# Four PSUM banks instead of five for the sums of a column scan

## The chip, the cores and the metric

The kernel runs on all 8 cores of one Trainium2 chip, each on its own half image, with no exchange between cores. The time is the device time of the slowest core in microseconds, as a median of runs. A core has TensorE (PE; PEld is its weight load), VectorE (DVE), ScalarE (ACT), GpSimd (POOL) and SyncE (SP).

## The reference

Three gated normalisations of a (4, 1024, 32, 32) tensor come first (the change does not touch them), then a scan over the 32 columns, forward and back, in which each column is made from the one before it:

```python
Wc = conv_w[:, :, 0, 4]

def step(prev, x_i):
    y = jnp.einsum('oc,nch->noh', Wc, prev) + conv_b[None, :, None]
    y = jnp.where(y >= 0, y, prelu_a * y)
    cur = y + x_i
    return (cur, cur)

_, fwd_rest = jax.lax.scan(step, x[0], x[1:])
fl = jnp.concatenate([x[0:1], fwd_rest], axis=0)
_, bwd_rest = jax.lax.scan(step, fl[-1], fl[:-1], reverse=True)
```

## The kernel before

A core holds 16 rows of one image, with its 1024 channels as 8 tiles of 128 partitions. The scan has 62 steps (31 forward, 31 back). In a step the 1024 x 1024 weights meet one column of 1024 channels by 16 rows. For precision each weight is a sum of two fp16 numbers (w_hi, w_lo) and each value of the column a sum of three bf16 parts; the three parts lie side by side, so that a product streams 3 x 16 = 48 columns and VectorE adds the three results afterwards. A step has 8 output tiles x 8 input tiles x 2 = 128 such products, and the biases.

The input tiles come in three groups, GROUPS: tiles 0 to 2, 3 to 5, 6 and 7. The output tiles lie in five PSUM banks, BANKS: tile 0; 1 and 2; 3; 4 and 5; 6 and 7. A unit of work of TensorE is one bank with one input group. UNITS gives the order of units within a step, with None for the bias of a bank, a product over the three parts of all tiles of the bank (48 columns for one tile, 96 for two), which also starts the bank's sum. The first bias of a step waits for banks_read. The first unit that uses input group j waits for parts_ready[j]. The last product of a bank counts up bank_done.

VectorE does 17 operations in a step, in the order written out at the end of the kernel:

- summed(i, q) waits for bank q and adds its three parts into y (TENSOR_REDUCE, line 1169);
- rectified(i, q), "bent" below, makes the leaky maximum of group q (L1178) once its y is there;
- added(i, q) adds the normed column (L1201) and so gives the first part of the next column's group q; the one of group 0 also waits for ScalarE's copy of the column before (carried);
- second_part(i, q) and third_part(i, q) take the remainders (TENSOR_TENSOR, L1153); the third counts up parts_ready[q], for which TensorE's next step waits.

Each operation of VectorE that reads what another of VectorE wrote waits for a semaphore of that one. ScalarE copies each new column away (L596, L598), GpSimd adds the skip in the second half, SyncE stores four columns at a time. TensorE runs the first two steps written out and 30 turns of a loop of two steps; the other engines' programs are written out.

Of the kernel before, what the change touches and what calls it, by code (L numbers as in the profile page):

```python
# [6 lines left out]
def gated_norm_and_column_scan_kernel(nc, x_own, x_other, w_t, gate_params, conv_bias, prelu_slope, out_cols):  # L7
# [14 lines left out]
    P, CT, COLS, ROWS = x_own.shape  # L22
# [31 lines left out]

    BANKS = (slice(0, 1), slice(1, 3), slice(3, 4), slice(4, 6), slice(6, 8))
    GROUPS = (slice(0, 3), slice(3, 6), slice(6, 8))
    LAST_BANK = (1, 3, 4)
    PARTS = 3  # L60


    UNITS = ((0, None), (1, None), (2, None), (2, 0), (3, None), (3, 0), (1, 0), (0, 0), (0, 1), (4, None), (1, 1),
             (0, 2), (1, 2), (2, 1), (2, 2), (3, 1), (3, 2), (4, 1), (4, 2), (4, 0))

# [7 lines left out]
    with ctx:  # L75
        def sb(name, shape, dt=fp32):
            return ctx.enter_context(nc.sbuf_tensor(name, shape, dt))

        def pb(name, shape, dt=fp32):
            return ctx.enter_context(nc.psum_tensor(name, shape, dt))  # L80

        def sem(name):
            return ctx.enter_context(nc.semaphore(name))
# [8 lines left out]
        w_hi = sb("w_hi", [P, CT, C], fp16)  # L92
        w_lo = sb("w_lo", [P, CT, C], fp16)
# [13 lines left out]
        bias_parts = sb("bias_parts", [P, P], bf16)  # L107
        bias_places = sb("bias_places", [P, CT, PARTS, ROWS], bf16)
# [31 lines left out]
        unit = tmp("unit", [P, N, NSTAT, CT])  # L140
# [35 lines left out]
        pulled = tmp("pulled", [P, N, CT])  # L176


        ps_out = [pb(f"ps_out{q}", [P, 512]) for q in range(len(BANKS))]
        ps_sums = [ps_out[r][:, 0:SUMMED] for r in range(2)]  # L180
        ps_values = pb("ps_values", [P, 2 * 512])
        ps_group = ps_out[3]
# [69 lines left out]
        parts_ready = [sem(f"parts_ready{j}") for j in range(len(GROUPS))]  # L252
# [40 lines left out]
        upper = now[:, :, :, :, :].rearrange("p b c s r -> p (b c s r)").bitcast(bf16)\  # L293
# [6 lines left out]
        def by_slot(q):  # L300

            count = BANKS[q].stop - BANKS[q].start
            return ps_out[q][:, 0:count * PARTS * ROWS].rearrange("p (c s r) -> p c s r", c=count, s=PARTS)
# [306 lines left out]
        def _(pe):  # L610
# [20 lines left out]
            for ct in range(CT):  # L631
# [4 lines left out]
                for b, plane in enumerate(planes):  # L636
# [4 lines left out]
                    for w in range(0, COLS, PIECE):  # L641
                        last = pe.matmul(ps_sums[ct % 2], ident_mean[:, :], plane[:, w:w + PIECE, :],  # L642
                                         start=(b == 0 and w == 0), stop=(b == len(planes) - 1 and w + PIECE == COLS))
# [4 lines left out]
            for layer in range(LAYERS + 1):  # L648
# [25 lines left out]
                for t in range(2 * NSTAT):  # L674
# [4 lines left out]
                    last = pe.transpose(ps_halves[t // NSTAT][:, t % NSTAT * P:(t % NSTAT + 1) * P], copied(t), ident[:, :])  # L679
# [20 lines left out]
                k = ROUNDS - 1  # L700
# [33 lines left out]
            def out_tile(q, o):  # L734
                return by_slot(q)[:, o - BANKS[q].start, :, :].rearrange("p s r -> p (s r)")

            def bias_products(q):

                flat = "p c s r -> p (c s r)"
                return pe.matmul(by_slot(q).rearrange(flat), bias_parts[:, :],  # L740
                                 bias_places[:, BANKS[q], :, :].rearrange(flat), start=True, stop=False)

            def unit_products(b, q, j, last_j, taken):
                for o in range(BANKS[q].start, BANKS[q].stop):
                    lanes = slice(o * P, (o + 1) * P)
                    for k in range(GROUPS[j].start, GROUPS[j].stop):
                        parts = upper[:, b, k, :, :, 1].rearrange("p s r -> p (s r)")
                        ends = (j, o, k) == (last_j, BANKS[q].stop - 1, GROUPS[j].stop - 1)
                        first = pe.matmul(out_tile(q, o), w_hi[:, k, lanes], parts, start=False, stop=False)  # L749
                        if taken is not None:  # L750
                            first.then_inc(taken, -1)
                            taken = None
                        last = pe.matmul(out_tile(q, o), w_lo[:, k, lanes], parts, start=False, stop=ends)  # L753
                return last


            ends_with = {q: [j for p, j in UNITS if p == q][-1] for q in range(len(BANKS))}
            pe.wait_ge(bias_split, 3 * PARTS)
            pe.wait_ge(affine_ready, 1)

            def two_steps(first):

                for b in range(2):
                    waited = set()
                    for q, j in UNITS:
                        if j is None:
                            if q == 0:
                                pe.wait_ge(banks_read[b], 1)
                            product = bias_products(q)
                            if q == 0:  # L770
                                product.then_inc(banks_read[b], -1)
                            continue
                        if j not in waited:

                            pe.wait_ge(parts_ready[j], 1)
                            if first and b == 0:
                                pe.wait_ge(w_lo_done, 2 * GROUPS[j].stop)
                        last = unit_products(b, q, j, ends_with[q], None if j in waited else parts_ready[j])
                        waited.add(j)
                        if j == ends_with[q]:  # L780
                            last.then_inc(bank_done, 1)

            two_steps(True)
# [5 lines left out]
        def _(dve):  # L789
# [56 lines left out]
            for ct in range(CT):  # L846
                for b, plane in enumerate((x_sb, other_sb)):
                    dve.wait_ge(x_loaded[ct][b], 16)
                    last = dve.tensor_reduce(half_max[:, b, ct:ct + 1], plane[:, ct, :, :], AX.XY, ALU.max)
# [316 lines left out]
            def summed(i, q):  # L1166

                dve.wait_ge(bank_done, i * len(BANKS) + q + 1)
                total = dve.tensor_reduce(y[:, BANKS[q], :], by_slot(q).rearrange("p c s r -> p c r s"), AX.X, ALU.add)  # L1169
                if q in LAST_BANK:  # L1170
                    total.then_inc(y_ready, 1)
                elif q == 2:
                    total.then_inc(banks_read[(i + 1) % 2], 1)

            def rectified(i, q):

                dve.wait_ge(y_ready, i * len(LAST_BANK) + q + 1)
                dve.scalar_tensor_tensor(bent[:, GROUPS[q], :], y[:, GROUPS[q], :], slope[:, 0:1], y[:, GROUPS[q], :],  # L1178
                                         ALU.mult, ALU.max).then_inc(bent_ready, 1)

            def added(i, q):

                w, tiles = scan_column(i), GROUPS[q]
                dve.wait_ge(bent_ready, i * len(GROUPS) + q + 1)
                if q == 0 and i < COLS - 1:

                    if w <= POOL_NORMS:
                        dve.wait_ge(norm_ready, w)
                    else:
                        dve.wait_ge(late_norm_ready, CT * (1 + [w in range(*span) for span in NORM_PASSES].index(True)))  # L1190
                if q == 0 and w == 0:

                    dve.wait_ge(first_gated, 1)
                if q == 0 and i > 0:

                    dve.wait_ge(carried, i)
                if w == 0:
                    dve.scalar_tensor_tensor(out_sb[:, w, tiles, :], bent[:, tiles, :], side[:, 0:1], out_sb[:, w, tiles, :],
                                             ALU.mult, ALU.add).then_inc(new_ready, 1)
                else:  # L1200
                    dve.scalar_tensor_tensor(now[:, (i + 1) % 2, tiles, 0, :], bent[:, tiles, :], w_unit[:, 0:1],  # L1201
                                             state[:, w, tiles, :], ALU.mult, ALU.add).then_inc(new_ready, 1)

            def second_part(i, q):
                if scan_column(i) > 0:
                    dve.wait_ge(new_ready, i * len(GROUPS) + q + 1)
                    rest((i + 1) % 2, GROUPS[q], 0).then_inc(rest_ready, 1)

            def third_part(i, q):
                if scan_column(i) > 0:  # L1210
                    dve.wait_ge(rest_ready, i * len(GROUPS) + q + 1)
                    rest((i + 1) % 2, GROUPS[q], 1).then_inc(parts_ready[q], 1)

            for i in range(STEPS):

                summed(i, 0)
                summed(i, 1)
                rectified(i, 0)
                summed(i, 2)
                added(i, 0)  # L1220
                summed(i, 3)
                second_part(i, 0)
                rectified(i, 1)
                third_part(i, 0)
                added(i, 1)
                summed(i, 4)
                second_part(i, 1)
                rectified(i, 2)
                third_part(i, 1)
                added(i, 2)  # L1230
                second_part(i, 2)
                third_part(i, 2)
# [37 lines left out]
```

## Time and profile before

| | us |
|---|---|
| median of 3 runs (lowest, highest) | 298.45 (297.31, 300.36) |
| the profiled execution | 299.06 |
| its span on the slowest core, core 5 | 297.3 |
| spans of the other cores | 291.9 to 295.6 |
| TensorE busy | 279.3 |
| VectorE busy | 235.2 |

The time is that of the slowest core with what lies around its span. Busy times count an operation from its start to its end; operations that overlap are counted once, and ends of matmuls are modelled, so that starts are the better measure on TensorE. The scan takes up the span from its first quarter on.

### The profile page before, as it was taken

To read this page: it belongs to the slowest core of one execution; us is meant where nothing else is said; L and a number is where in the kernel's file an instruction comes from. 1 tells how busy PE (TensorE), PEld (TensorE's weight loads), DVE (VectorE), ACT (ScalarE), POOL (GpSimd) and SP (SyncE) were. 2 spreads that over 40 slices of the span, in tenths; PEclk is the share of its full clock that TensorE was granted. 3 is DMA by queue.
4 is the path that set the end of the run, shared out by engine and by line. 5 is a ranking of instruction groups with operands and counts; after the bars stand their busy time and mean duration, and the time that the engine had idled before them with its cause. 6 is when DMAs were issued, how large, how long until landed. Compare 5 with 4: busy or idle time off the path is not lost.

```text
span 297.3 us, 19245 instructions; the slowest of 8 cores (291.9 to 297.3 us)
## 1 busy us (share of the span) xinstructions
PE 279.3 (94%) x8531; PEld 249.0 (84%) x8531; DVE 235.2 (79%) x1348; ACT 80.1 (27%) x208; POOL 35.6 (12%) x108
## 2 busy tenths in 40 slices
PE   4767898989999999999999999999999999999996
PEld 4654443434999999999999999999999999999996
DVE  2475679988678888888888888887888888887886
ACT  5474966464643223100000000111111111111110
POOL 8453300001000000000000000111111111111110
PEclk9995999999999999999999999999999999999999
DMA  6999300000000000000000000000000000000001
GB/s 192 254 237 332 129 0 1 2 0 0 7 4 0 1 0 0 1 0 0 0 1 0 0 1 0 0 35 1 35 0 36 0 35 1 35 0 35 1 35 35
DMA packets 5252, 10.78 MB, mean 36 GB/s; under 512 B 1112, under 2 KB 1264, under 8 KB 5232
## 3 DMA queue, kind: packets, MB, share of 16 engines
q1 hardware_dynamic: 5232, 10.56, 11.7%
q8 instruction: 6, 0.10, 0.1%
q14 instruction: 14, 0.11, 0.1%
HBM read 8.46 MB, written 2.10 MB: 36 GB/s over the span
## 4 chain that ended last, share of the span: by engine, by line
PE 82%; DVE 7%; SPq 4%; DMA 3%; issue 2%; ACT 1%; POOL 0%; POOLq 0%; DVEq 0%; ACTq 0%
PE ps_out L749 35%; PE ps_out L753 33%; PE ps_out L740 4%; DMA other_sb<-x_other 3%; PE ps_spare L614 2%; SPq L315 2%; PE ps_out L625 2%; SPq L316 2%; DVE below_flags L1061 1%; DVE w_hi L963 1%; PE ps_values L625 1%; PE ps_values L679 1%; PE ps_out L642 1%; DVE y L1169 1%; PE ps_out L614 1%
## 5 line engine op out<-in xcount | busy, mean ns | idle before, releaser
L749 PE MATMUL ps_out<-now,w_hi 128*128 128x48 bf16 x3968 | 212.4, 183 | 0.4 <-issue 0.3
L753 PE MATMUL ps_out<-now,w_lo 128*128 128x48 bf16 x3968 | 212.4, 183 | 0.1
L749 PEld LDWEIGHTS ps_out<-now,w_hi 128*128 128x128 f16 x3968 | 207.3, 95 | 4.4 <-issue 0.3
L753 PEld LDWEIGHTS ps_out<-now,w_lo 128*128 128x128 f16 x3968 | 206.9, 96 | 0.5 <-issue 0.5
L1169 DVE TENSOR_REDUCE y<-ps_out 128x16 f32<-128x48 f32 x310 | 71.8, 233 | 32.8 <-PE ps_out L753 32.8
L1153 DVE TENSOR_TENSOR now<-now 128x48 f32<-128x48 f32 (+1 forms) x370 | 73.0, 198 | 4.7 <-DVE now L1153 0.5
L1178 DVE SCALAR_TENSOR_TENSOR bent<-y,slope 128x48 f32<-128x48 f32 x186 | 49.0, 263 | 2.3
L1201 DVE SCALAR_TENSOR_TENSOR now<-bent,w_unit,state 128x48 f32<-128x48 f32 x183 | 48.1, 263 | 0.1
L740 PE MATMUL ps_out<-bias_places,bias_parts 128*128 128x48 bf16 x310 | 40.6, 195 | 0.0
L598 ACT ACTIVATE out_sb<-now,state_scale 128x128 f32<-128x128 f32 x31 | 12.5, 404 | 97.1 <-DVE now L1201 97.1
L482 POOL TENSOR_TENSOR out_sb<-out_sb,x_sb 128x128 f32<-128x128 f32 x31 | 14.2, 457 | 158.5 <-ACT out_sb L598 158.5
L596 ACT ACTIVATE state<-now 128x128 f32<-128x128 f32 x30 | 9.3, 310 | 84.6 <-DVE now L1201 84.6
L740 PEld LDWEIGHTS ps_out<-bias_places,bias_parts 128*128 128x128 bf16 x310 | 21.2, 96 | 0.5 <-issue 0.3
L614 PE MATMUL ps_spare<-ones_bf 128*128 128x512 bf16 x54 | 15.0, 408 | 0.0
L625 PE MATMUL ps_out<-w_raw,ident_scaled 128*128 128x512 f32 x22 | 12.0, 626 | 0.0
L642 PE MATMUL ps_out<-halves_added,ident_mean 128*128 128x128 f32 x40 | 6.6, 315 | 5.5 <-POOL halves_added L419 5.5
L642 PEld LDWEIGHTS ps_out<-halves_added,ident_mean 128*128 128x128 f32 x40 | 5.6, 218 | 6.3 <-issue 3.4
L511 ACT ACTIVATE w_waste<-w_raw 128x512 bf16<-128x512 f32 x16 | 9.9, 617 | 2.8 <-DMA w_raw<-w_t 2.8
L1061 DVE TENSOR_SCALAR_CACHE_REDUCE below_flags<-ps_values,moves_sb 128x384 uint8<-128x384 f32 x15 | 9.3, 618 | 1.6 <-PE ps_values L679 1.1
L539 ACT ACTIVATE signs_sb<-ps_values,moves_sb 128x384 bf16<-128x384 f32 x15 | 8.7, 580 | 3.9 <-DVE cells L1086 2.7
L614 PEld LDWEIGHTS ps_spare<-ones_bf 128*128 128x128 bf16 x54 | 5.4, 111 | 4.5 <-issue 1.4
L642 PE MATMUL ps_out<-x_sb,ident_mean 128*128 128x128 f32 x24 | 5.1, 382 | 4.1 <-DMA x_sb<-x_own 4.1
(216 smaller groups left out, 192.8 us busy)
## 6 DMA issues: line engine op xcount, KB each, us to landing
w_raw<-w_t SPq DMA_DIRECT2D x8, 512.0 KB, 11.8
x_sb<-x_own SPq DMA_DIRECT2D x8, 256.0 KB, 6.9
other_sb<-x_other SPq DMA_DIRECT2D x8, 256.0 KB, 7.3
out_cols<-out_sb SPq DMA_DIRECT2D x7, 256.0 KB, 2.0
out_cols<-out_sb SPq DMA_DIRECT2D x1, 192.0 KB, 1.9
params<-gates SPq DMA_DIRECT2D x1, 60.0 KB, 5.7
bias_rows<-conv_bias SPq DMA_DIRECT2D x3, 4.0 KB
out_cols<-out_sb SPq DMA_DIRECT2D x1, 48.0 KB, 1.5
```

What stands on the lines that cost most here:

```text
L482: pool.tensor_tensor(out_sb[:, w, :, :], out_sb[:, w, :, :], x_sb[:, :, w, :], ALU.add)\
L598: act.activation(out_sb[:, w, :, :], fresh, ACT.Copy, scale=state_scale[:, 0:1]).then_inc(carried, 1)
L614: pe.matmul(bank[:, :], ones_bf[:, :], ones_bf[:, :].unsqueeze(1).broadcast_to([P, 4, P]), start=True, stop=True)
L625: pe.matmul(ps_lo[nth], ident_scaled[:, :], w_raw[:, nth // 2, columns], start=True, stop=False)
L642: last = pe.matmul(ps_sums[ct % 2], ident_mean[:, :], plane[:, w:w + PIECE, :], start=(b == 0 and w == 0), stop=(b == len(planes) - 1 and ...
L740: return pe.matmul(by_slot(q).rearrange(flat), bias_parts[:, :], bias_places[:, BANKS[q], :, :].rearrange(flat), start=True, stop=False)
L749: first = pe.matmul(out_tile(q, o), w_hi[:, k, lanes], parts, start=False, stop=False)
L753: last = pe.matmul(out_tile(q, o), w_lo[:, k, lanes], parts, start=False, stop=ends)
L1153: return dve.tensor_tensor(now[:, b, tiles, part + 1, :], now[:, b, tiles, part, :], upper[:, b, tiles, part, :, 1], ALU.subtract)
L1169: total = dve.tensor_reduce(y[:, BANKS[q], :], by_slot(q).rearrange("p c s r -> p c r s"), AX.X, ALU.add)
L1178: dve.scalar_tensor_tensor(bent[:, GROUPS[q], :], y[:, GROUPS[q], :], slope[:, 0:1], y[:, GROUPS[q], :], ALU.mult, ALU.max).then_inc(bent_ ...
L1201: dve.scalar_tensor_tensor(now[:, (i + 1) % 2, tiles, 0, :], bent[:, tiles, :], w_unit[:, 0:1], state[:, w, tiles, :], ALU.mult, ALU.add). ...
```

## The change

Tiles 3, 4 and 5, the second group, get one bank with one sum in place of two banks with two sums. TensorE's unit is now one output tile with one input group, in an order of its own, and UNITS marks the biases by BIAS and the bank. Bank 0 (tile 0) is started by its bias, as before; the other three banks are started by their first product, and their bias comes late, only over the columns of the first part (16 for each tile). banks_read is counted up by the sum of bank 0, and no longer by the sum of the third bank. VectorE has 16 operations in a step in a new order.

```diff
-    BANKS = (slice(0, 1), slice(1, 3), slice(3, 4), slice(4, 6), slice(6, 8))
+    BANKS = (slice(0, 1), slice(1, 3), slice(3, 6), slice(6, 8))
     GROUPS = (slice(0, 3), slice(3, 6), slice(6, 8))
-    LAST_BANK = (1, 3, 4)
+    LAST_BANK = (1, 2, 3)
...
-    UNITS = ((0, None), (1, None), (2, None), (2, 0), (3, None), (3, 0), (1, 0), (0, 0), (0, 1), (4, None), (1, 1),
-             (0, 2), (1, 2), (2, 1), (2, 2), (3, 1), (3, 2), (4, 1), (4, 2), (4, 0))
+    BIAS = "bias"
+    UNITS = ((BIAS, 0), (3, 0), (5, 0), (0, 0), (2, 0), (1, 0), (4, 0), (1, 1), (0, 1), (2, 1), (0, 2), (BIAS, 1), (1, 2), (2, 2),
+             (3, 2), (5, 2), (4, 2), (4, 1), (5, 1), (BIAS, 2), (3, 1), (6, 1), (7, 1), (7, 0), (6, 2), (6, 0), (BIAS, 3),
+             (7, 2))
...
             def bias_products(q):
 
+                if q > 0:
+                    return pe.matmul(by_slot(q)[:, :, 0, :], bias_parts[:, :], bias_places[:, BANKS[q], 0, :],
+                                     start=False, stop=False)
...
-                elif q == 2:
+                else:
                     total.then_inc(banks_read[(i + 1) % 2], 1)
...
                 rectified(i, 0)
+                added(i, 0)
+                second_part(i, 0)
                 summed(i, 2)
-                added(i, 0)
+                third_part(i, 0)
+                rectified(i, 1)
+                added(i, 1)
                 summed(i, 3)
-                second_part(i, 0)
-                rectified(i, 1)
-                third_part(i, 0)
-                added(i, 1)
-                summed(i, 4)
                 second_part(i, 1)
                 rectified(i, 2)
                 third_part(i, 1)
```

VectorE, one step of the scan before, from the sum of bank 0 to the added of group 1 (y is what the sums make, bent what rectified makes, now the next column in its parts; the numbers of the banks are shown):

```order
L1169 TENSOR_REDUCE y<-ps_out0 128x16 [waits bank_done]
L1169 TENSOR_REDUCE y<-ps_out1 128x32 [waits bank_done]
L1178 SCALAR_TENSOR_TENSOR bent<-y,slope 128x48 [waits y_ready]
L1169 TENSOR_REDUCE y<-ps_out2 128x16 [waits bank_done]
L1201 SCALAR_TENSOR_TENSOR now<-bent,w_unit,state 128x3x16 [waits carried,late_norm_ready,bent_ready]
L1169 TENSOR_REDUCE y<-ps_out3 128x32 [waits bank_done]
L1153 TENSOR_TENSOR now<-now 128x3x16 [waits new_ready]
L1178 SCALAR_TENSOR_TENSOR bent<-y,slope 128x48 [waits y_ready]
L1153 TENSOR_TENSOR now<-now 128x3x16 [waits rest_ready]
L1201 SCALAR_TENSOR_TENSOR now<-bent,w_unit,state 128x3x16 [waits bent_ready]
```

VectorE, the same stretch of a step after the change:

```order
L1177 TENSOR_REDUCE y<-ps_out0 128x16 [waits bank_done]
L1177 TENSOR_REDUCE y<-ps_out1 128x32 [waits bank_done]
L1186 SCALAR_TENSOR_TENSOR bent<-y,slope 128x48 [waits y_ready]
L1209 SCALAR_TENSOR_TENSOR now<-bent,w_unit,state 128x3x16 [waits carried,late_norm_ready,bent_ready]
L1161 TENSOR_TENSOR now<-now 128x3x16 [waits new_ready]
L1177 TENSOR_REDUCE y<-ps_out2 128x48 [waits bank_done]
L1161 TENSOR_TENSOR now<-now 128x3x16 [waits rest_ready]
L1186 SCALAR_TENSOR_TENSOR bent<-y,slope 128x48 [waits y_ready]
L1209 SCALAR_TENSOR_TENSOR now<-bent,w_unit,state 128x3x16 [waits bent_ready]
```

The sums of the third and fourth bank stood between the bent, the added and the second part of group 0; these three now follow one another, and the one sum of tiles 3 to 5 stands behind them.

TensorE before, from the first product that waits for group 2, four products of tile 0, on to the first of the eight with which tiles 1 and 2 end bank 1:

```order
L749 MATMUL ps_out0<-now,w_hi 128x48 [waits parts_ready2]
L753 MATMUL ps_out0<-now,w_lo 128x48
L749 MATMUL ps_out0<-now,w_hi 128x48
L753 MATMUL ps_out0<-now,w_lo 128x48
L749 MATMUL ps_out1<-now,w_hi 128x48
```

TensorE, the same place after the change:

```order
L752 MATMUL ps_out0<-now,w_hi 128x48 [waits parts_ready2]
L757 MATMUL ps_out0<-now,w_lo 128x48
L752 MATMUL ps_out0<-now,w_hi 128x48
L757 MATMUL ps_out0<-now,w_lo 128x48
L742 MATMUL ps_out1<-bias_places,bias_parts 128x2x16
L752 MATMUL ps_out1<-now,w_hi 128x48
```

The bias of bank 1, now 32 columns wide, has moved from the head of the step to here, so that 13 products and no longer 12 stand from the wait to the end of bank 1.

## Rows read from the trace of the kernel before

**Rows 1.** The page: TensorE's busy time and its granted clock in 40 slices.

```profile
PE 279.3 (94%) x8531; PEld 249.0 (84%) x8531; DVE 235.2 (79%) x1348; ACT 80.1 (27%) x208; POOL 35.6 (12%) x108
...
PEclk9995999999999999999999999999999999999999
```

**Rows 2.** The page: the chain that ended last, by engine.

```profile
PE 82%; DVE 7%; SPq 4%; DMA 3%; issue 2%; ACT 1%; POOL 0%; POOLq 0%; DVEq 0%; ACTq 0%
```

**Rows 3.** VectorE's groups by form, 110 to 290: busy, mean ns, idle before.

```profile
L1169 DVE TENSOR_REDUCE y<-ps_out 128x32 f32<-128x96 f32 x153 | 38.6, 252 | 0.0
L1178 DVE SCALAR_TENSOR_TENSOR bent<-y,slope 128x48 f32<-128x48 f32 x102 | 27.4, 269 | 1.8
...
L1169 DVE TENSOR_REDUCE y<-ps_out 128x16 f32<-128x48 f32 x101 | 20.6, 204 | 25.5 <-PE ps_out L753 25.5
```

**Rows 4.** Timeline of VectorE in one step: start, duration, operation, idle time before.

```profile
151.37 0.21 DVE L1169 TENSOR_REDUCE y<-ps_out 128x16 f32<-128x48 f32 x1 [0.50 <-PE ps_out L753]
151.57 0.26 DVE L1169 TENSOR_REDUCE y<-ps_out 128x32 f32<-128x96 f32 x1
151.87 0.27 DVE L1178 SCALAR_TENSOR_TENSOR bent<-y,slope 128x48 f32<-128x48 f32 x1
...
152.17 0.27 DVE L1201 SCALAR_TENSOR_TENSOR now<-bent,w_unit,state 128x48 f32<-128x48 f32 x1
152.35 0.25 DVE L1169 TENSOR_REDUCE y<-ps_out 128x32 f32<-128x96 f32 x1
152.52 0.20 DVE L1153 TENSOR_TENSOR now<-now 128x48 f32<-128x48 f32 x1
152.64 0.27 DVE L1178 SCALAR_TENSOR_TENSOR bent<-y,slope 128x48 f32<-128x48 f32 x1
152.82 0.20 DVE L1153 TENSOR_TENSOR now<-now 128x48 f32<-128x48 f32 x1
152.94 0.27 DVE L1201 SCALAR_TENSOR_TENSOR now<-bent,w_unit,state 128x48 f32<-128x48 f32 x1
...
153.58 0.20 DVE L1153 TENSOR_TENSOR now<-now 128x48 f32<-128x48 f32 x1
153.70 0.25 DVE L1201 SCALAR_TENSOR_TENSOR now<-bent,w_unit,state 128x32 f32<-128x32 f32 x1
153.99 0.42 DVE L1153 TENSOR_TENSOR now<-now 128x32 f32<-128x32 f32 x2
```

**Rows 5.** Timeline of TensorE in the same step: the products named in the text.

```profile
149.64 0.18 PE L749 MATMUL ps_out<-now,w_hi 128*128 128x48 bf16 x1
...
150.58 0.18 PE L749 MATMUL ps_out<-now,w_hi 128*128 128x48 bf16 x1
...
151.08 0.18 PE L749 MATMUL ps_out<-now,w_hi 128*128 128x48 bf16 x1
...
151.15 0.18 PE L753 MATMUL ps_out<-now,w_lo 128*128 128x48 bf16 x1
...
151.35 0.18 PE L753 MATMUL ps_out<-now,w_lo 128*128 128x48 bf16 x1
...
152.97 0.25 PE L740 MATMUL ps_out<-bias_places,bias_parts 128*128 128x48 bf16 x3
153.17 0.18 PE L749 MATMUL ps_out<-now,w_hi 128*128 128x48 bf16 x1
```

**Rows 6.** The chain in order of time, 78 to 93: the first biases of three steps.

```profile
81.71 0.09 PE ps_out L740 x3
...
85.51 0.09 PE ps_out L740 x3
...
89.48 0.21 PE ps_out L740 x3
```

**Rows 7.** TensorE ahead of the scan: a timeline row, and a stretch's busy times, clock, DMA.

```profile
23.53 2.04 PE L642 MATMUL ps_out<-halves_added,ident_mean 128*128 128x128 f32 x8 [2.72 <-POOL halves_added L419]
...
25.00:30.00 5.00, 4.53 (x15) 2.09 (x15) 3.52 (x33) 3.16 (x11) 1.60 (x8) 0.51 1.02 341
```

More of the change, by code:

```diff
@@ L176, in gated_norm_and_column_scan_kernel @@
         pulled = tmp("pulled", [P, N, CT])
-        ps_out = [pb(f"ps_out{q}", [P, 512]) for q in range(len(BANKS))]
+        ps_out = [pb(f"ps_out{q}", [P, 512]) for q in range(5)]
         ps_sums = [ps_out[r][:, 0:SUMMED] for r in range(2)]
@@ L741, in bias_products, with unit_products @@
                                  bias_places[:, BANKS[q], :, :].rearrange(flat), start=True, stop=False)
[L743 to L753, printed above, removed]
-                return last
-            ends_with = {q: [j for p, j in UNITS if p == q][-1] for q in range(len(BANKS))}
+            def unit_products(b, q, o, j, begins, ends, taken):
+                lanes = slice(o * P, (o + 1) * P)
+                for k in range(GROUPS[j].start, GROUPS[j].stop):
+                    parts = upper[:, b, k, :, :, 1].rearrange("p s r -> p (s r)")
+                    first = pe.matmul(out_tile(q, o), w_hi[:, k, lanes], parts,
+                                      start=begins and k == GROUPS[j].start, stop=False)
+                    if taken is not None:
+                        first.then_inc(taken, -1)
+                        taken = None
+                    last = pe.matmul(out_tile(q, o), w_lo[:, k, lanes], parts, start=False,
+                                     stop=ends and k == GROUPS[j].stop - 1)
+                return last
+            bank_of = {o: q for q, tiles in enumerate(BANKS) for o in range(tiles.start, tiles.stop)}
+            of_bank = [[unit for unit in UNITS if bank_of.get(unit[0]) == q] for q in range(len(BANKS))]
             pe.wait_ge(bias_split, 3 * PARTS)
@@ L764, in two_steps @@
                     waited = set()
-                    for q, j in UNITS:
-                        if j is None:
-                            if q == 0:
+                    for o, j in UNITS:
+                        if o == BIAS:
+                            if j == 0:
                                 pe.wait_ge(banks_read[b], 1)
-                            product = bias_products(q)
-                            if q == 0:
+                            product = bias_products(j)
+                            if j == 0:
                                 product.then_inc(banks_read[b], -1)
                             continue
+                        q = bank_of[o]
                         if j not in waited:
@@ L777, in two_steps @@
                                 pe.wait_ge(w_lo_done, 2 * GROUPS[j].stop)
-                        last = unit_products(b, q, j, ends_with[q], None if j in waited else parts_ready[j])
+                        begins, ends = q > 0 and (o, j) == of_bank[q][0], (o, j) == of_bank[q][-1]
+                        last = unit_products(b, q, o, j, begins, ends, None if j in waited else parts_ready[j])
                         waited.add(j)
-                        if j == ends_with[q]:
+                        if ends:
                             last.then_inc(bank_done, 1)
```

## The prediction

> **What bounds the kernel now.** I read the page first, then the chain of waits, then one step of the scan in the timeline, VectorE and TensorE side by side. All times are us. The page gives TensorE 94% of the span and a granted clock of 9 tenths or more in all of forty slices but the fourth [rows 1], and the chain of what ended last is 82% TensorE [rows 2]. Both mislead here, because ends of matmuls are modelled and cover short gaps. The starts tell more. A 48-column product starts every 0.025: the eight from 151.15 to 151.35 take 0.20. From T0 = 149.64, where the step's first product that reads group 0 starts, to 151.35, where the last product of bank 1 starts, are 65 of them and two biases of 96 columns; of the 1.71, 0.042 is left for each of these [rows 5]. A step of 133 products then needs 128 + 2 times 0.025 plus 3 times 0.042, that is 3.38, but T0 comes again at 153.17, after 3.53 [rows 5]. The missing 0.15 lies in front of T0: the three biases begin at 152.97 and would be through at 153.06, and the product that wants group 0 starts at 153.17 [rows 5], 0.11 later (the other 0.04 TensorE lost just ahead, where its loop of two steps turns over).
>
> So the step is a loop through both engines. TensorE ends bank 1 (start of its last product 151.35); 0.22 later, at 151.57, VectorE's sum of bank 1 starts [rows 4, 5]; VectorE works through its list to the third part of group 0, which starts at 152.82 and takes 0.20; 0.15 after its end T0' = 153.17 follows. VectorE's own idle time, 0.50 a step, lies in front of the sum of bank 0 [rows 4], and the sums of 48 columns are the ones that wait for TensorE in all steps [rows 3].
>
> Two prices of VectorE matter. An operation that needs the result of the one just ahead of it starts after its whole duration and 0.03 to 0.04 more: sum of bank 1 at 151.57 (0.26), bent of group 0 at 151.87; added of group 2 at 153.70 (0.25), its second part at 153.99 [rows 4]. I take 0.035. One that needs nothing fresh starts sooner: 0.18 after the start of an added (152.17 to 152.35), 0.17 after that of a 96-column sum (152.35 to 152.52), 0.12 after that of a part of 48 (152.52 to 152.64) [rows 4]. The order of now puts a sum into each such shadow.
>
> **What the change removes.** A sum per step goes: the 48-column one (0.204) and the first 96-column one (0.252) [rows 3] become one of 144 columns. No row shows that form. 48 more columns cost 0.048, so a third tile gives 0.300; bounds 0.25 (as the two-tile one) and 0.35 (twice the step per tile); I take 0.300, and 0.22 to the start of the next operation where that is independent (0.17 + 0.05). One bias product goes and three shrink: 132 products of at most 0.025 are 3.30 instead of 3.38. A bias of 32 columns has no row; it costs between 0.017 (in proportion) and 0.025 (the 48-column one), and only one lies on the loop, so at most 0.008 a step, 0.5 in all; I take 0.025. Bank 1 is now ended by the 67th product after T0 and not by the 68th, with no wide bias ahead of it: 1.65 instead of 1.71. The first bias of a step is now released by the sum of bank 0, so earlier; TensorE did not wait there, since its biases stand ahead of a later wait. ScalarE's copy, for which the first added of a step waits, starts at the end of group 2's added and is done long before; no queue of SyncE or GpSimd is passed.
>
> **What it adds.** The list of VectorE now has no sum between bent and added of group 0 and none between added and its second part. From S, the start of the sum of bank 1: bent of group 0 at 0.30; added at 0.30 + 0.269 + 0.035 = 0.604; second part at 0.908; sum of bank 2 at 1.03 (0.12 after); third part of group 0 at 1.25, ended 1.45; bent of group 1 when that sum is done, 1.03 + 0.300 + 0.035 = 1.363. Now these two stand at 152.82 + 0.20 - 151.57 = 1.45 and 152.64 - 151.57 = 1.07 [rows 4]. So group 0 is ready no sooner, and group 1 starts 0.29 later. From there on the two lists hold the same operations in the same order (the third part of group 0, which stood behind the bent of group 1, lay in its shadow: added followed at 152.94, 0.30 on, as it must anyway). So everything behind moves by 0.29: the third part of group 1, ended at 153.58 + 0.20 = S + 2.21, to 2.50, and the third part of group 2, ended at 153.99 + 0.42 = S + 2.84, to 3.13 [rows 4].
>
> Who waits for that: TensorE, at its first products of groups 1 and 2. Before the change the first of them, at 150.58, is 0.94 after T0 and the second, at 151.08, 1.44 after T0 [rows 5], while the parts for the second were ready (S + 2.84 + 0.15 = 2.99, T0 being S + 1.60) 1.39 after T0: 0.05 to spare. In the new list of units they come 36 and 54 products after T0, at 0.90 and 1.35, with the parts ready at 2.50 + 0.15 - 1.60 = 1.05 and 3.13 + 0.15 - 1.60 = 1.68. So TensorE waits 0.15 for group 1, starts group 2 at 1.50 at the soonest and waits another 0.18 there. Behind the second wait stand all that ends banks 0 and 1: 4 products of tile 0, the bias, 8 of tiles 1 and 2. The loop thus closes another way, with all of VectorE's list in it:
>
> S to the third part of group 2, ended: 3.13. To the product that takes it: 0.15. To the start of the 13th product: 12 x 0.025 = 0.30. To the sum of bank 1: 0.22. Period 3.80 instead of 3.53. The terms are rounded to hundredths, so the difference lies between 0.25 and 0.28; I take 0.265.
>
> The hand-over of 0.15 is measured at the wait for group 0 alone [rows 4, 5]; at the other two no row shows a wait. Its bounds are 0.035 (what VectorE needs behind itself) and 0.22 (TensorE to VectorE); I take 0.15, because it is the same pair of engines in the same direction.
>
> The sum: there are 62 steps. The first one has all its parts at hand and closes by group 0, at 1.65 + 0.22 + 1.45 + 0.15 = 3.47: -0.06. Sixty follow at +0.265: +15.9. The last ends later by its two waits: +0.33. The third and fourth step, in which TensorE now stands still for 0.27 and 0.44 beyond the usual (81.71 to 85.51 is 3.80, to 89.48 is 3.97 [rows 6]), give back what their new waits cover: up to 0.33 each, I take -0.5 together (bounds 0 and -0.7). Total +15.6. The profiled execution took 299.06 (span 297.3), so it would be 314.7; it lies 0.2% over the median of 298.45, and the same on the median is **314.0**.
>
> **A page on this.** VectorE is idle 0.50 in each step and yet makes TensorE wait [rows 4, 5]. The Trainium skill, "Perfetto Trace Analysis", section "Optimizing Scalar/DVE Operations", advises for that case to break instructions up so that work is completed sooner; the change joins two. By that rule the time rises, as in the sum; by the same section's remark that grouping helps a saturated engine it would fall, but these rows show no saturated VectorE.
>
> **The rivals.** *The old loop stays in charge: faster.* If groups 1 and 2 came in time, the period would be the 3.47 of the first step, 62 x -0.06 = -3.7: 294.7. For it: fewer products and fewer operations. Against it: it decides only if the third part of group 2 ends by S + 1.60 + 1.35 - 0.15 = 2.80, and it ends at S + 2.84 now. The Trainium skill, "VectorE: DVE Perf Modes", section "Rules for kernel authors", says of chained operations to minimise their count; by that alone the 62 fewer sums point this way. Chance 0.05.
>
> *VectorE's idle time takes it up: no change.* 0.50 of idle is more than 0.29, so 298.5. Against it: that idle time is itself a wait for bank 0, whose last products stand behind group 2. Chance 0.03.
>
> *The waits in mid-stream are cheap: slower by less.* With a hand-over of 0.035 at group 2 the period is 3.69, 60 x 0.15 = 9.2 and about 9 in all: 307.5. It needs a product that starts as soon as it may, which at T0 it does not. Chance 0.06.
>
> *The clock falls.* The clock was 0.51 from 25 to 30, after a gap of 2.72 on TensorE [rows 7]. At half of it 48 columns take about what 96 take now, 0.042, a step 132 x 0.042 = 5.5, and 60 such steps +118: 417. Against it: TensorE's longest new gap is 0.18. Chance 0.02.
>
> **How the numbers follow.** My forecast gets 0.84. Its own bounds: the rounding, 60 x 0.015 = 0.9 either way; the joined sum at 0.25 or 0.35, 60 x 0.05 = 3 either way; the ends 0.5; the spread of the runs, a few tenths of a per cent around their median. That is 310.5 to 317.5. The cheap hand-over lies below it, so the range begins at 308.5 and ends at 317.5. Changes under 1% can't be told from none. Slower by over 1%: 0.84 + 0.06 + 0.02 = 0.92; within 1%: 0.03; faster: 0.05.
>
> **What the profile of the changed kernel would show.** The first product of group 0 every 3.80. Two new gaps on TensorE, before the first products of groups 1 and 2, of 0.15 and 0.18, and the one before group 0 kept. On VectorE, one sum of 144 columns at 0.30; added 0.30 after bent in groups 0 and 1; bent of group 1 1.36 after the sum of bank 1 started; the idle time before the sum of bank 0 about 0.45. Granted clock 1.0 in the scan. I am wrong if VectorE starts dependent operations sooner than rows 4 show, if TensorE takes up groups 1 and 2 without 0.15 between, or if the joined sum is far from 0.30.

## The result and the profile after

The changed kernel takes 314.52 us (median of 4 runs, 311.57 to 315.15) against 299.39 for the one before in the same session; the ratio, which here and below leaves disturbed runs out and so need not be that of the medians, is 1.058, 95% interval 1.052 to 1.064. The forecast was 314.0, within 308.5 to 317.5, and slower.

The page of the changed kernel hardly tells that anything got worse. TensorE's busy share is 94% as in [rows 1], although its products became fewer; the clock is full in the whole scan.

```profile
PE 294.0 (94%) x8469; PEld 255.0 (82%) x8469; DVE 247.4 (79%) x1286; ACT 80.1 (26%) x208; POOL 35.5 (11%) x108
...
PEclk9977999999999999999999999999999999999999
```

The starts tell it. The timeline of TensorE in one step (as [rows 5]; start, duration, operation):

```profile
165.85 0.18 PE L752 MATMUL ps_out<-now,w_hi 128*128 128x48 bf16 x1
...
166.72 0.18 PE L757 MATMUL ps_out<-now,w_lo 128*128 128x48 bf16 x1
166.91 0.18 PE L752 MATMUL ps_out<-now,w_hi 128*128 128x48 bf16 x1
...
167.34 0.18 PE L757 MATMUL ps_out<-now,w_lo 128*128 128x48 bf16 x1
...
167.53 0.18 PE L752 MATMUL ps_out<-now,w_hi 128*128 128x48 bf16 x1
...
167.83 0.18 PE L757 MATMUL ps_out<-now,w_lo 128*128 128x48 bf16 x1
...
169.34 0.18 PE L742 MATMUL ps_out<-bias_places,bias_parts 128*128 128x32 bf16 x1
169.36 0.18 PE L752 MATMUL ps_out<-now,w_hi 128*128 128x48 bf16 x1
...
169.46 0.18 PE L745 MATMUL ps_out<-bias_places,bias_parts 128*128 128x48 bf16 x1
169.64 0.18 PE L752 MATMUL ps_out<-now,w_hi 128*128 128x48 bf16 x1
```

T0 comes back after 169.64 - 165.85 = 3.79 us; it was 3.53. Starts 0.19 apart, where 0.025 is the rule, stand ahead of the first product of group 1 (166.72 to 166.91) and of group 2 (167.34 to 167.53). Both are new. The one ahead of group 0 (169.46 to 169.64) is the old one. Each matmul lasts 0.18 in the records, so that the records on either side of such a gap all but touch: that is why the busy share doesn't show it.

VectorE in the same step (as [rows 4]):

```profile
167.83 0.21 DVE L1177 TENSOR_REDUCE y<-ps_out 128x16 f32<-128x48 f32 x1 [0.44 <-PE ps_out L757]
168.05 0.26 DVE L1177 TENSOR_REDUCE y<-ps_out 128x32 f32<-128x96 f32 x1
168.35 0.27 DVE L1186 SCALAR_TENSOR_TENSOR bent<-y,slope 128x48 f32<-128x48 f32 x1
168.65 0.27 DVE L1209 SCALAR_TENSOR_TENSOR now<-bent,w_unit,state 128x48 f32<-128x48 f32 x1
168.95 0.21 DVE L1161 TENSOR_TENSOR now<-now 128x48 f32<-128x48 f32 x1
169.08 0.30 DVE L1177 TENSOR_REDUCE y<-ps_out 128x48 f32<-128x144 f32 x1
169.30 0.20 DVE L1161 TENSOR_TENSOR now<-now 128x48 f32<-128x48 f32 x1
169.41 0.27 DVE L1186 SCALAR_TENSOR_TENSOR bent<-y,slope 128x48 f32<-128x48 f32 x1
169.72 0.27 DVE L1209 SCALAR_TENSOR_TENSOR now<-bent,w_unit,state 128x48 f32<-128x48 f32 x1
...
170.36 0.20 DVE L1161 TENSOR_TENSOR now<-now 128x48 f32<-128x48 f32 x1
...
170.76 0.42 DVE L1161 TENSOR_TENSOR now<-now 128x32 f32<-128x32 f32 x2
```

From the sum of bank 1, at S = 168.05, to the bent of group 1, at 169.41, are 1.36 (before 1.07 [rows 4]); to the end of the third part of group 2, 170.76 + 0.42, are 3.13 (before 2.84). The bent, the added and the second part of group 0 start 0.30 apart, each at the end of the one before it and a little more, and nothing of use lies between.

Over the scan, from TensorE's first product of w_hi to its last:

```profile
L752 PE MATMUL ps_out<-now,w_hi x3968: 182/183/197, 74.6 to 309.8; 128*128 128x48 bf16 x199
```

309.8 - 74.6 = 235.2, and the same products of the kernel before run from 74.7 to 294.4, 219.7: 15.5 more, all of it in the scan. So it is on every core: the scan takes 234.6 to 235.2 on the eight cores, against 219.4 to 220.2 before, 15.0 more in the mean. The cores differ in when they begin it, at 69.5 to 74.6 (68.8 to 74.7 before), so which of them is the slowest is settled ahead of the scan.

### The profile page after: what moved, and what is told of

It is laid out like the page before. It is cut to its first block, busy times and chain, and to the rows that moved or that the text cites. A ratio compares the mean times of both kernels' runs of the same rounds, so it can differ in the third digit from the quotient of the medians.

```text
span 312.7 us, 19059 instructions; the slowest of 8 cores (307.1 to 312.7 us)
## 1 busy us (share of the span) xinstructions
PE 294.0 (94%) x8469; PEld 255.0 (82%) x8469; DVE 247.4 (79%) x1286; ACT 80.1 (26%) x208; POOL 35.5 (11%) x108
## 4 chain that ended last, share of the span: by engine, by line
PE 83%; DVE 6%; SPq 4%; DMA 3%; issue 2%; ACT 1%; POOL 0%; POOLq 0%; DVEq 0%; ACTq 0%
PE ps_out L752 40%; PE ps_out L757 32%; DMA other_sb<-x_other 3%; SPq L317 2%; PE ps_spare L616 2%; PE ps_out L627 2%; SPq L318 1%; DVE below_flags L1069 1%; DVE w_hi L971 1%; PE ps_out L742 1%; PE ps_out L745 1%; PE ps_values L627 1%; PE ps_values L681 1%; PE ps_out L616 0%; PE ps_out L629 0%
## 5 line engine op out<-in xcount | busy, mean ns | idle before, releaser
L752 PE MATMUL ps_out<-now,w_hi 128*128 128x48 bf16 x3968 | 227.9, 183 | 1.5 <-issue 0.5
L757 PE MATMUL ps_out<-now,w_lo 128*128 128x48 bf16 x3968 | 227.9, 183 | 0.0
L752 PEld LDWEIGHTS ps_out<-now,w_hi 128*128 128x128 f16 x3968 | 213.3, 96 | 15.0 <-issue 0.9
L757 PEld LDWEIGHTS ps_out<-now,w_lo 128*128 128x128 f16 x3968 | 211.9, 96 | 0.0
L1177 DVE TENSOR_REDUCE y<-ps_out 128x16 f32<-128x48 f32 x248 | 62.9, 254 | 30.1 <-PE ps_out L757 29.0
L742 PE MATMUL ps_out<-bias_places,bias_parts 128*128 128x32 bf16 x186 | 33.2, 178 | 0.0
L742 PEld LDWEIGHTS ps_out<-bias_places,bias_parts 128*128 128x128 bf16 x186 | 17.8, 96 | 0.0
L745 PE MATMUL ps_out<-bias_places,bias_parts 128*128 128x48 bf16 x62 | 11.3, 183 | 0.0
L644 PEld LDWEIGHTS ps_out<-halves_added,ident_mean 128*128 128x128 f32 x40 | 6.3, 243 | 5.0 <-DVE cent L843 3.0
```

What stands on the lines that cost most here:

```text
L742: return pe.matmul(by_slot(q)[:, :, 0, :], bias_parts[:, :], bias_places[:, BANKS[q], 0, :], start=False, stop=False)
```

## The experiments

The theory A of the expectations is that of the forecast: the bent of group 1 starts late on VectorE, all behind it is late, and TensorE waits at its first products of groups 1 and 2. B puts the cost on TensorE (the order of units, the late biases, the starts by a product), C on the joined sum. Where runs are compared by their period, it is T0 to T0 in the steady scan; S is the start of the sum of bank 1, as in the forecast.

**One operation of VectorE moved.** In the changed kernel:

```diff
                 added(i, 0)
-                second_part(i, 0)
                 summed(i, 2)
+                second_part(i, 0)
                 third_part(i, 0)
```

> The changed kernel with one operation of VectorE moved: the joined sum of tiles 3 to 5 stands ahead of the second part of group 0 instead of behind it; the third part of group 0 stays ahead of the bent of group 1. Theory A (the bent of group 1 starts late on VectorE, and everything behind it): the sum is done 0.24 us sooner, but the third part of group 0 still waits for the second part, and the bent of group 1 stands behind it in the list, so it starts as late as before; the period stays 3.79 us and the time 314 to 315 us. Theory B (TensorE's new order of units, its late biases or its starts cost the time): no change either. Theory C (the joined sum's place alone is the cause): the period falls by about 0.2 us and the time to about 302 us.

Measured: 316.48 against 300.07 for the kernel before beside it, ratio 1.054 (1.045 to 1.063); period 3.789. The sum came earlier and nothing was gained: C in its form of "the sum's place alone" falls. The timeline of VectorE shows what took its place.

```profile
170.27 0.30 DVE L1177 TENSOR_REDUCE y<-ps_out 128x48 f32<-128x144 f32 x1
170.49 0.44 DVE L1161 TENSOR_TENSOR now<-now 128x48 f32<-128x48 f32 x2
170.85 0.26 DVE L1186 SCALAR_TENSOR_TENSOR bent<-y,slope 128x48 f32<-128x48 f32 x1
```

The joined sum is through at 170.57, but the second and third part of group 0 (170.49, 0.44 for both, the third waiting for the second) stand ahead of the bent of group 1 in the list, and it starts at 170.85.

**A second one moved with it.**

```diff
                 added(i, 0)
-                second_part(i, 0)
                 summed(i, 2)
-                third_part(i, 0)
+                second_part(i, 0)
                 rectified(i, 1)
+                third_part(i, 0)
                 added(i, 1)
```

> As the run before, and the bent of group 1 also moved ahead of the third part of group 0. TensorE's program is that of the changed kernel. Theory A: the bent of group 1 starts 1.12 us after the sum of bank 1 instead of 1.36, all that follows it comes 0.24 us sooner, TensorE waits no longer for group 1 and 0.04 us for group 2; the period falls to 3.56 us, the time to 300 to 302 us. Theory B: 314 us stay, since TensorE's order, biases and starts are the same. Theory C (the joined sum costs by its length): the period stays above 3.7 us.

Measured: 302.20 against 300.07, ratio 1.004 (1.000 to 1.009); period 3.560. The timeline of VectorE, the same part of a step, and the two T0 of it on TensorE:

```profile
166.12 0.27 DVE L1209 SCALAR_TENSOR_TENSOR now<-bent,w_unit,state 128x48 f32<-128x48 f32 x1
166.30 0.30 DVE L1177 TENSOR_REDUCE y<-ps_out 128x48 f32<-128x144 f32 x1
166.52 0.20 DVE L1161 TENSOR_TENSOR now<-now 128x48 f32<-128x48 f32 x1
166.64 0.27 DVE L1186 SCALAR_TENSOR_TENSOR bent<-y,slope 128x48 f32<-128x48 f32 x1
166.82 0.20 DVE L1161 TENSOR_TENSOR now<-now 128x48 f32<-128x48 f32 x1
```

```profile
163.61 0.18 PE L752 MATMUL ps_out<-now,w_hi 128*128 128x48 bf16 x1
...
167.17 0.18 PE L752 MATMUL ps_out<-now,w_hi 128*128 128x48 bf16 x1
```

The sum now lies in the shadow of the added (0.18 after its start), and the bent of group 1 follows as soon as the sum is done, 0.12 after the second part ahead of it. TensorE's program is word for word that of the changed kernel, with the same units, late biases and one bank for three tiles, and 0.23 of the 0.26 us a step are gone. B and C fall here as the cause of these. The 0.03 that stay are small prices of both: the bent of group 1 stands at S + 1.12, where two sums let it start at S + 1.07, and one narrow bias more stands ahead of the end of bank 1 (0.05 and 0.025), less the 0.05 that group 2 had to spare.

**The old order of units** in the changed kernel, with VectorE's list as changed:

```diff
-    UNITS = ((BIAS, 0), (3, 0), (5, 0), (0, 0), (2, 0), (1, 0), (4, 0), (1, 1), (0, 1), (2, 1), (0, 2), (BIAS, 1), (1, 2), (2, 2),
...
+    UNITS = ((BIAS, 0), (3, 0), (4, 0), (5, 0), (1, 0), (2, 0), (0, 0), (0, 1), (1, 1), (2, 1), (0, 2), (1, 2), (BIAS, 1), (2, 2),
+             (3, 1), (3, 2), (4, 1), (5, 1), (4, 2), (BIAS, 2), (5, 2), (6, 1), (7, 1), (6, 2), (7, 2), (6, 0), (BIAS, 3), (7, 0))
```

> The changed kernel with its four banks, late biases and VectorE list, but TensorE's units in the order of the kernel before (tile by tile; each late bias ahead of its bank's last unit). Theory A: the loop runs through VectorE's list and the 13 products from the first of group 2 to the end of bank 1, which are the same: period 3.79 us, time 314 to 315 us. Theory B (the new order of units is the cause): back to about 3.55 us and 300 us.

Measured: 316.09 against 300.07, ratio 1.047 (1.036 to 1.058); period 3.800. The order of units is not the cause.

**Less work on TensorE.** The second product of each pair is left out in bank 3:

```diff
                     first = pe.matmul(out_tile(q, o), w_hi[:, k, lanes], parts,
-                                      start=begins and k == GROUPS[j].start, stop=False)
+                                      start=begins and k == GROUPS[j].start,
+                                      stop=q == 3 and ends and k == GROUPS[j].stop - 1)
...
-                    last = pe.matmul(out_tile(q, o), w_lo[:, k, lanes], parts, start=False,
-                                     stop=ends and k == GROUPS[j].stop - 1)
+                    last = first
+                    if q < 3:
+                        last = pe.matmul(out_tile(q, o), w_lo[:, k, lanes], parts, start=False,
+                                         stop=ends and k == GROUPS[j].stop - 1)
```

> The changed kernel without the products of w_lo for the output tiles 6 and 7 (left out: the low half of a quarter of the weights): 116 products a step instead of 132, all 16 of them behind the end of bank 1. Theory A: 0.40 us less work of TensorE per step goes into the wait ahead of the first product of group 0, that is from 0.15 to about 0.55 us, and the period stays 3.79 us: 314 to 315 us. Rival (TensorE, 94% busy on the page, sets the time): 62 x 0.40 = 25 us less, about 290 us.

Measured: 315.01 against 300.07, ratio 1.047 (1.040 to 1.055); period 3.800. The last bias of a step and the product that waits for group 0, on TensorE:

```profile
171.86 0.18 PE L745 MATMUL ps_out<-bias_places,bias_parts 128*128 128x48 bf16 x1
172.44 0.18 PE L752 MATMUL ps_out<-now,w_hi 128*128 128x48 bf16 x1 [0.39 <-DVE now L1164]
```

They lie 0.58 apart, where they lay 0.18 apart: the 0.40 of left-out work became a wait, and now that it is longer than a record the trace names it, with VectorE as the releaser. An engine at 94% busy was not the bound: of the changed kernel's 132 products a step only the 13 from the first of group 2 to the end of bank 1 lie on the loop.

**VectorE's new list in the kernel before**, with its five banks and its early biases:

```diff
                 rectified(i, 0)
-                summed(i, 2)
                 added(i, 0)
-                summed(i, 3)
                 second_part(i, 0)
+                summed(i, 2)
+                summed(i, 3)
+                third_part(i, 0)
                 rectified(i, 1)
-                third_part(i, 0)
                 added(i, 1)
```

> The kernel before with VectorE's list alone changed: bent, added and second part of group 0 follow one another, and the two sums of tiles 3 to 5, still two, stand behind them; TensorE's program, its banks and its early biases are those of before. Theory A: the bent of group 1 starts 0.35 us later than before (0.30 in the changed kernel, and a second sum more), TensorE waits about 0.13 us each for groups 1 and 2, the period is 3.85 us and the time 317 to 319 us. Rival (the joining into one bank or TensorE's part is the cause): near 300 us.

Measured: 317.20 against 297.09, ratio 1.062 (1.054 to 1.069); period 3.833, a little under the 3.85 expected. On VectorE, the sum of bank 1, the bent of group 1 and the end of group 2:

```profile
151.52 0.26 DVE L1169 TENSOR_REDUCE y<-ps_out 128x32 f32<-128x96 f32 x1
...
152.95 0.27 DVE L1178 SCALAR_TENSOR_TENSOR bent<-y,slope 128x48 f32<-128x48 f32 x1
...
154.29 0.42 DVE L1153 TENSOR_TENSOR now<-now 128x32 f32<-128x32 f32 x2
```

The bent stands at S + 1.43, the last part ends at S + 3.19, and TensorE waits 0.12 for group 1 and for group 2. No bank is joined, TensorE's program is untouched, and the loss is all there and somewhat more. So the order of VectorE's list is enough by itself. In this order the joined sum even helps: the changed kernel ends its list at S + 3.13, 0.06 sooner, of which its extra bias takes 0.025 back.

**Late, narrow biases** on the kernel before, each ahead of its bank's last unit; the sum of bank 0 releases the first one, and banks, VectorE's list and the order of tiles stay:

```diff
-    UNITS = ((0, None), (1, None), (2, None), (2, 0), (3, None), (3, 0), (1, 0), (0, 0), (0, 1), (4, None), (1, 1),
...
+    UNITS = ((BIAS, 0), (3, 0), (4, 0), (5, 0), (1, 0), (2, 0), (0, 0), (0, 1), (1, 1), (2, 1), (0, 2), (1, 2), (BIAS, 1), (2, 2),
+             (3, 1), (BIAS, 2), (3, 2), (4, 1), (5, 1), (4, 2), (BIAS, 3), (5, 2), (6, 1), (7, 1), (6, 2), (7, 2), (6, 0), (BIAS, 4), (7, 0))
```

> One part of the change alone, on the kernel before: five banks, VectorE's list and the order of units as before (tile by tile), but banks 1 to 4 started by their first product and their biases late and narrow, each ahead of its bank's last unit; the sum of bank 0 releases the first bias. TensorE's own work falls from 3.38 to 3.33 us a step. Theory A (loops through both engines set the period): the start of group 0 to the end of bank 1 shortens by 0.06 us, but the biases now stand behind the first product of group 2, one ahead of the end of bank 1 and three more ahead of the end of the last bank, whose sum VectorE wants 0.75 us after the sum before it; TensorE waits some 0.08 us for group 2 and VectorE for the last bank, and the period rises to about 3.57 us, 1% over before: 302 to 303 us. Rival (TensorE's work counts): 62 x 0.05 = 3 us less than before, about 297 us.

Measured: 302.01 against 297.09, ratio 1.016 (1.010 to 1.021); period 3.583. It does less on TensorE and is slower: 0.050 x 61 = 3.1 us or 1.0% by the period, and the rest of the ratio, up to 0.6%, is not accounted for by the scan's steady part. The late biases are not free where they stand, behind the first product of group 2. As expected, VectorE now waits for the last bank (its sum starts 0.23 after the added of group 1, where 0.185 is enough) and TensorE 0.08 for group 2. In the changed kernel a late bias costs one product of 0.025 on the loop.

**Two tuned versions.** Both have orders of units in which the bias of bank 1 stands ahead of the first product of group 2; the first has four banks and the VectorE list of the run with two moved lines, the second five banks and the list of the kernel before:

```diff
+    UNITS = ((BIAS, 0), (5, 0), (0, 0), (1, 0), (2, 0), (BIAS, 1), (4, 0), (0, 1), (2, 1), (4, 1), (1, 1), (0, 2), (2, 2), (1, 2),
+             (3, 0), (4, 2), (5, 2), (BIAS, 2), (3, 1), (5, 1), (3, 2), (7, 2), (7, 1), (6, 0), (6, 2), (BIAS, 3), (6, 1), (7, 0))
```

> Four banks with the VectorE list of run e2_sum_and_bent_early and an order of units in which the bias of bank 1 stands ahead of the first product of group 2 and more products do. Theory A: the wait for group 2 falls from 0.03 to about 0.01 us and the period from 3.56 to about 3.535 us, that of the kernel before: within half a per cent of before. Rival (four banks cost by themselves): 3.56 us or more stay, 0.5% or more over before.

```diff
+    UNITS = ((BIAS, 0), (3, 0), (2, 0), (1, 0), (5, 0), (BIAS, 1), (0, 0), (BIAS, 2), (5, 1), (1, 1), (2, 1), (0, 1), (0, 2), (2, 2),
+             (1, 2), (4, 1), (3, 1), (3, 2), (4, 2), (5, 2), (BIAS, 3), (4, 0), (7, 1), (6, 2), (6, 0), (BIAS, 4), (7, 2), (7, 0), (6, 1))
```

> Five banks with the VectorE list of before, late narrow biases, and an order of units in which the biases of banks 1 and 2 stand ahead of the first product of group 2. Theory A: period about 3.526 us, 0.007 us under before, so 0.4 us or 0.15% less, not to be told from before. Rival (the 0.08 us of TensorE's work that goes counts): 62 x 0.05 = 3 us or 1% less.

Measured: 298.55, ratio 1.000 (0.996 to 1.005), and 299.19, ratio 1.002 (0.997 to 1.006), against 297.09; both periods 3.533, that of the kernel before. No version beat the kernel before. With four banks two prices cancel:

```profile
154.45 0.26 DVE L1175 TENSOR_REDUCE y<-ps_out 128x32 f32<-128x96 f32 x1
...
155.76 0.20 DVE L1159 TENSOR_TENSOR now<-now 128x48 f32<-128x48 f32 x1
...
156.11 0.18 PE L750 MATMUL ps_out<-now,w_hi 128*128 128x48 bf16 x1
```

The loop is again the one through group 0. Its third part ends at S + 1.51 and no longer at S + 1.45, since the bent ahead of it follows the joined sum; from T0, 156.11, to the next S, 3.533 after 154.45, are 1.88 where they were 1.93, since the biases on that stretch are narrower and fewer. So the joined sum costs 0.055 a step, and the biases give 0.056 back. The other 0.02 or so of the 0.08 us that TensorE has less to do, off the loop, do nothing.

With five banks another loop closes, which the expectation does not name:

```profile
153.34 0.18 PE L750 MATMUL ps_out<-now,w_hi 128*128 128x48 bf16 x1
...
155.22 0.18 PE L755 MATMUL ps_out<-now,w_lo 128*128 128x48 bf16 x1
155.22 0.27 DVE L1207 SCALAR_TENSOR_TENSOR now<-bent,w_unit,state 128x48 f32<-128x48 f32 x1
155.44 0.26 DVE L1175 TENSOR_REDUCE y<-ps_out 128x32 f32<-128x96 f32 x1
...
156.31 0.42 DVE L1159 TENSOR_TENSOR now<-now 128x32 f32<-128x32 f32 x2
...
156.88 0.18 PE L750 MATMUL ps_out<-now,w_hi 128*128 128x48 bf16 x1
```

From the first product of group 2 (153.34) to the last of the last bank (155.22), 0.22 on to VectorE's sum of that bank (155.44), on to the end of the third part of group 2 (156.73), and 0.15 on to the first product of group 2 of the next step (156.88): 1.88 + 0.22 + 1.29 + 0.15, which is 3.53 but for rounding. VectorE waits 0.045 a step for the last bank, and this loop, no longer the one through group 0, sets the period, so that the 0.007 expected is not there. The run with late, narrow biases closes the same way, with 1.93 for the first term and so 3.58.

## Why the prediction was right

- *The loop through both engines.* Shown: the period followed VectorE's list (3.79 to 3.56 by two moved lines, 3.53 to 3.83 by the list alone) and did not follow 0.40 us of TensorE's work behind the end of bank 1.
- *The two prices of VectorE.* A dependent operation starts at the end of its source and 0.03 to 0.04 more, also in the new order (168.35 + 0.27 to 168.65, 168.65 + 0.27 to 168.95). The bent of group 1 was forecast at S + 1.363 and stands at S + 1.36.
- *The joined sum*, no row of which existed, was put at 0.300; it took 0.30 (169.08) and 0.22 to the next start.
- *The narrow bias*, between 0.017 and 0.025, took 0.025 like the others (169.34 to 169.36 in rounded starts; 0.025 in the mean of the scan).
- *The hand-over in mid-stream* was taken as 0.15, the row of another place. The third part of group 1 ends at 170.36 + 0.20 = 170.56 and its product starts at 170.70; that of group 2 ends at 171.18 and its product starts at 171.32: 0.14 in both, as at group 0 (169.30 + 0.20 to 169.64). The rival that priced it at 0.035 is out.

```profile
170.70 0.18 PE L752 MATMUL ps_out<-now,w_hi 128*128 128x48 bf16 x1
...
171.32 0.18 PE L752 MATMUL ps_out<-now,w_hi 128*128 128x48 bf16 x1
```

- *The period* was forecast at 3.80 and is 3.79; the two new waits were forecast at 0.15 and 0.18 and are 0.165 each (0.19 less the 0.025 between any two products).
- *The ends* were mis-sized on the slowest core. Of the 0.5 us that the stalls of the third and fourth step should give back, those steps gave 0.2 there: they last 4.03 and 4.16 with a next one shortened to 3.70, together 0.5 over three usual steps, where they were 0.71 over before [rows 6]. Those stalls differ from core to core in both kernels; in the mean of the eight, the first ten periods hold 0.80 more than ten usual ones before the change and 0.15 after it, so that 0.65 came back.
- *The sum* was forecast at +15.6 (its terms as written add up to 15.67). The scans show +15.5 between the two profiled cores and +15.0 in the mean of eight; the medians differ by 15.1. The ratio of 1.058 says more, some 17 us of 298 (an estimate), and the forecast's own ratio, 314.0 to 298.45 or 1.052, lies at the lower end of its interval. The scan does not hold these 2 us, and the record does not tell what does. So the forecast of one step is right by its terms, and that 314.0 came within 0.5 of the median owes something to luck.
- *No change because VectorE idles* is out: its idle time ahead of the sum of bank 0 is still 0.44 a step (forecast 0.45), since that sum waits for products that wait for VectorE. *The clock*: the granted clock was 1.00 from 74 to 310, with three waits of 0.15 to 0.17 a step.
- The advice of the Trainium skill, "Perfetto Trace Analysis", section "Optimizing Scalar/DVE Operations", to break instructions up where an unsaturated VectorE makes another engine wait, agrees with the direction of the result, but for a small part of it alone: with the better list the joined sum makes what follows it 0.05 later, and 0.23 of the 0.26 a step come from the order. The advice of the Trainium skill, "VectorE: DVE Perf Modes", section "Rules for kernel authors", to minimise the count of chained operations does not decide here: 62 fewer of them went with 15 us more, and in the tuned pair 16 and 17 operations a step have the same period of 3.533. In one and the same order 16 did go with a shorter period than 17, 3.79 and 3.83, TensorE's part being changed too.

## What to carry to other kernels

Where two engines hand a recurrence back and forth, lay out one period with starts from the timeline, add up each loop through both engines, by every group and by every bank that a sum waits for, and look which hand-over has the least to spare; busy shares and idle times say little about it. On a chain of small dependent operations the order decides more than their number: put an independent operation into the shadow of each dependent pair, and look at what stands behind an operation in the list before moving it, since one move alone may gain nothing. Before joining two pieces of work, ask when the last of its inputs is there.

## What was not expected of the hardware

Three kernels with different banks, lists and orders (the one before and both tuned ones) came to the same period of 3.533 us, although the sums put them at 3.533, 3.535 and 3.526. It looked like a floor, but their traces show none: each closes by a loop of its own, the first two through group 0 with 0.055 and 0.056 us traded between the engines, the third through the sum of the last bank, at 3.53 and not at the 3.526 of its sum. The equal periods are a coincidence of this case.
